# Attention over two graphs: the last group attended in two parts (tiles 0 to 2, tile 3) instead of three, with f32r output products for tiles 0 to 2 and new places in the step loop

## The chip, the cores and the metric

One Trainium2 chip, eight cores, sixteen graphs; each core computes two graphs with all of the weights, and no core waits for another. The metric is device microseconds of the slowest core, as a median of several runs.

## The reference

```python
def reference(x, adj, Wq, Wk, Wv, Wo):          # x (16, 512, 256), adj (16, 512, 512), 8 heads of 32
    q, k, v = heads(x @ Wq), heads(x @ Wk), heads(x @ Wv)
    scores = einsum('bhnd,bhmd->bhnm', q, k) / sqrt(32)
    scores = where(adj.astype(bool)[:, None], scores, -inf)
    out = einsum('bhnm,bhmd->bhnd', softmax(scores), v)   # back to (16, 512, 256)
    return layernorm(x + relu(out) @ Wo)        # over the last axis, eps 1e-5
```

## The kernel before

In this document "graph one" is the loop's b = 0 and "graph two" is b = 1. The 512 nodes of a graph are four tiles of 128. The eight heads are two groups of four (group 0 and group 1). A step is one head and one tile of 128 nodes, so a graph has 32 steps; in graph two, steps 0 to 15 are group 0, steps 16 to 31 group 1, four steps for each tile. So steps 28 to 31 are the last group's tile 3.

Each step goes round four engines. TensorE forms the scores of a tile, `scores` (L311), three steps ahead, in three banks. VectorE masks them and takes the row minimum, `mask_and_min` (L799). ScalarE takes the exponential with its sum, `exp` (L675). TensorE turns the 128x512 result into four 128x128 pieces, `turn` (L336), in two banks. ScalarE (even steps, L685) or VectorE (odd steps, L820) copies that to SBUF, `copy_turned`, two or three steps later in its own queue. A score product waits for the mask of three steps before, and a turn for the copy of two steps before.

Everything else is put between the steps by hand: a line `if s == N:` in each engine's loop says behind which step a piece stands. Each engine runs its queue strictly in the order written and waits on semaphores. The pieces: products for Q, K (L342) and V (L367) in f32r with a high and a low half, three products each; `attend` (L397), the weighted sum of V over one group, four chunks of nodes, in fp32; `spread_rden` (L390), transposes of the widened reciprocals of the softmax sums; `relu` (L860), which multiplies by these; `project_out_whole` (L443), the output products of graph one; `add_residual` (L876), `node_stats` (L881) and `node_mean_var` (L886) on VectorE and four normalisations on GpSimd (L1122) for graph one's LayerNorm. `split_relu` on GpSimd (cast L1078, subtract L1080) makes the two f32r halves of a relu's result.

The last group of graph two has parts of its own, so that its LayerNorm can begin before the last tile is attended. `PARTS` says which tiles a part has. For each part there are `invert_part` on VectorE (L848, L850), which waits for the exponential of the part's last step; `spread_part` (L437) on TensorE; `copy_part_rden` (L717) on ScalarE; `attend_part` (L424) on TensorE, `relu_part` (L867) on VectorE. `project_out_tile` is the output product of one tile: `project_out_base` (L470), three f32r products of group 0, and `project_out_last` (L475), one fp32 product of group 1, straight from the relu. Behind that stand on VectorE `add_tile` (L896), `tile_stats` (L903), `tiles_variance` (L910), `normalise_tile` (L919), and the output DMAs.

Of the kernel before, what the change touches and what calls it, by code (L numbers as in the profile page):

```python
# [25 lines left out]
ALU = mybir.AluOpType  # L26
# [7 lines left out]
def build(nc, x, x_t, adj, wq, wk, wv, wo, out):  # L34
# [15 lines left out]
    PARTS = ((0, 2), (2, 3), (3, 4))  # L50
# [7 lines left out]
    with ExitStack() as ctx:  # L58
# [113 lines left out]
        s_t_relu = sem("s_t_relu")  # L172
        s_t_y = sem("s_t_y")
# [40 lines left out]
        def av_part(p):  # L214

            return (av_ps[:] if p < 2 else sc_ps[:, bank(1, STEPS - 1)])[:, nodes(p)]
# [86 lines left out]
        def _(pe):  # L303
# [104 lines left out]
            def attend_part(p, ms=range(NT)):  # L408

                if ms[0] == 0:  # L410
                    copied(1, GS + HG * PARTS[p][1])
                    if p == 0:

                        pe.wait_ge(s_relu, 3)
                    if p == 1:

                        pe.wait_ge(s_t_relu, 1)
                    if p == 1:

                        pe.wait_ge(s_t_relu, 1)  # L420
# [77 lines left out]
            for b in range(B):  # L498
                first, last = b == 0, b == B - 1
                for s in range(STEPS):  # L500
# [10 lines left out]
                    if first:  # L511
# [8 lines left out]
                        if s == 2:  # L520
# [5 lines left out]
                        if s == 4:  # L526
                            project_v(0, 0, 0, 1)
# [4 lines left out]
                        if s == 9:  # L532
# [22 lines left out]
                        if s == 22:  # L555
# [3 lines left out]
                        if s == 23:  # L559
# [24 lines left out]
                        if s == 29:  # L584
# [5 lines left out]
                    else:  # L590

                        if s == 3:
# [28 lines left out]
                        if s == 17:  # L621
                            project_out_whole(3)

                        if s == 22:
# [8 lines left out]
                        if s == 23:  # L633
                            attend(1, 0, (1,))
                        if s == 23:
                            attend(1, 0, (2,))
                        if s == 23:
# [30 lines left out]
        def _(act):  # L668
# [65 lines left out]
            for b in range(B):  # L734
                first, last = b == 0, b == B - 1
                for s in range(STEPS):
# [5 lines left out]
                    if first:  # L742
                        if s == 0:
                            high_qk(0, 1, work_ps[:, 0, :])
                        if s == 3:
# [7 lines left out]
                        if s == 19:  # L753
                            take_qk(1, 0, work_ps[:, 1, :])
                        if s == 23:
                            take_qk(0, 1, work_ps[:, 0, :])
                        if s == 25:
                            take_qk(1, 1, work_ps[:, 1, :])
                        if s == 25:
                            copy_rden(0, 0)  # L760
                        if s == 31:
                            copy_v(1, 0, 1)
                    else:
                        if s == 7:
# [3 lines left out]
                        if s == 25:  # L768
                            copy_rden(1, 0)
                        if s == 28:  # L770
                            copy_part_rden(0)
                        if s == 31:
                            copy_part_rden(1)
# [4 lines left out]
            copy_part_rden(2)  # L778
# [8 lines left out]
        def _(dve):  # L787
# [168 lines left out]
            for b in range(B):  # L956
                first, last = b == 0, b == B - 1
                for s in range(STEPS):
# [5 lines left out]
                    if first:  # L964
                        if s < NT - 1:
                            first_mask(s + 1)
                        if s == 3:
# [3 lines left out]
                        if s == 20:  # L971
# [3 lines left out]
                    else:  # L975
# [6 lines left out]
                        if s == 20:  # L982
                            add_residual(0)
                        if s == 26:
                            add_residual(1)
                        if s == 26:
                            node_stats(0)
                            node_stats(1)
                        if s == 26:
                            node_stats(2)  # L990
                        if s == 26:
# [3 lines left out]
                        if s == 28:  # L995
                            node_mean_var()
                        if s == 25:
                            invert_part(0)
                        if s == 29:
                            invert_part(1)  # L1000
                        if s == 29:
# [151 lines left out]
```

## Time and profile before

| what | value |
| --- | --- |
| median of 3 runs | 104.35 us (104.17 to 106.14) |
| profiled execution, its own time | 104.58 us |
| its span on the slowest core | 102.4 us |
| cores' spans | 99.8 to 102.4 us |
| granted TensorE clock, slowest core | 1.000 (the others 0.991 to 1.000) |
| busy: TensorE, VectorE, ScalarE, GpSimd | 93.0, 81.8, 76.3, 38.8 us |
| chain that ended last, by engine | TensorE 62%, VectorE 18%, DMA 11% |

A span is from the first to the last instruction of a core; the profiled execution's own time is a little longer. Busy time is the sum of an engine's instructions, not its share of the critical path. The chain is followed back from the last instruction to what released each step, so a piece of it is work that something later waited for.

### The profile page before, as it was taken

The page shows a single profiled execution, that of the slowest core. Times are in us where ns is not written, and L with a number is a line of the kernel's source. Part 1 is how long each engine was busy: PE and PEld are TensorE (multiplying, and loading weights), DVE is VectorE, ACT ScalarE, POOL GpSimd, SP SyncE. Part 2 cuts the span into 40 slices and gives each one's busy share as a digit, 9 for nine tenths or more (in the row PEclk, how much of TensorE's full clock was granted, in tenths as well). Part 3 has the DMA queues.
Part 4 walks back from the last instruction along what each step waited for, and adds up shares of the span by engine and source line. Part 5 has one row for each costly group of instructions (what it writes and reads, how often), then busy time and mean ns, then how long its engine had stood idle before and what let it go on. Part 6 is the DMA issues. An engine that isn't in the chain of part 4 may idle for free.

```text
span 101.7 us, 2153 instructions; the slowest of 8 cores (99.8 to 102.4 us)
## 1 busy us (share of the span) xinstructions
PE 93.0 (91%) x691; PEld 67.4 (66%) x691; DVE 81.8 (80%) x222; ACT 76.3 (75%) x187; POOL 38.8 (38%) x47
## 2 busy tenths in 40 slices
PE   5999783999999999999999999989999999999940
PEld 2354452899788858845999582789975828598810
DVE  2336999799997689935999793999999999986791
ACT  5300378599999999992999899699998975869510
POOL 3000224409930627479999400510002000999100
PEclk9999999999999999999999999999999999999999
DMA  2769689999996940888058840000000006000443
GB/s 23 213 147 295 218 203 218 222 147 326 239 216 202 291 147 6 201 209 208 2 117 209 206 93 1 0 3 0 0 6 0 0 3 203 12 0 0 147 158 108
DMA packets 9322, 12.71 MB, mean 125 GB/s; under 512 B 1120, under 2 KB 4704, under 8 KB 9312
## 3 DMA queue, kind: packets, MB, share of 16 engines
q1 hardware_dynamic: 9168, 12.46, 47.7%
q10 hardware_dynamic: 144, 0.13, 0.4%
q8 instruction: 5, 0.08, 0.3%
q14 instruction: 5, 0.04, 0.1%
HBM read 5.24 MB, written 1.05 MB: 62 GB/s over the span
## 4 chain that ended last, share of the span: by engine, by line
PE 62%; DVE 18%; DMA 11%; SPq 3%; issue 2%; ACT 1%; DVEq 0%
PE tr_ps L336 21%; PE sc_ps L311 12%; PE av_ps L397 11%; DVE probs L799 9%; DMA w_in<-in_L_gnn_Wq 7%; PE work_ps L342 5%; DMA stacks<-qk_parts 5%; DVE probs_t L820 4%; PE work_ps L367 4%; PE av_ps L424 3%; SPq L263 1%; PE work_ps L390 1%; DVE adj_in L919 1%; PE sc_ps L424 1%; SPq L242 1%
## 5 line engine op out<-in xcount | busy, mean ns | idle before, releaser
L675 ACT ACTIVATE probs<-probs,row_min 128x512 f32<-128x512 f32 x64 | 46.2, 724 | 3.9 <-DVE row_min L799 3.7
L799 DVE CUSTOM_DVE_ANT_0 probs<-sc_ps,mask 128x512 f32<-128x512 f32 x63 | 42.6, 686 | 4.5 <-PE sc_ps L311 3.2
L336 PE MATMUL tr_ps<-ident,probs 128*128 128x128 f32 x256 | 38.6, 273 | 1.1 <-DVE probs_t L820 0.6
L336 PEld LDWEIGHTS tr_ps<-ident,probs 128*128 128x128 f32 x256 | 31.1, 140 | 7.7 <-DVE probs_t L820 1.6
L311 PE MATMUL sc_ps<-stacks 96*128 96x512 f32 x60 | 27.3, 455 | 1.5 <-DMA stacks<-qk_parts 1.5
L685 ACT COPY probs_t<-tr_ps 128x512 f32<-128x512 f32 x33 | 19.0, 577 | 6.5 <-PE tr_ps L336 6.1
L820 DVE COPY probs_t<-tr_ps 128x512 f32<-128x512 f32 x31 | 21.3, 686 | 0.4 <-PE tr_ps L336 0.4
L311 PEld LDWEIGHTS sc_ps<-stacks 96*128 96x128 f32 x60 | 11.3, 189 | 7.5 <-DVE row_min L799 4.7
L675 ACT ACTIVATION_READ_ACCUMULATOR probs<-probs,row_min 128x1 f32 x64 | 12.2, 191 | 0.0
L397 PE MATMUL av_ps<-probs_t,v_sb 128*32 128x512 f32 x96 | 11.5, 598 | 0.0
L1055 POOL TENSOR_SCALAR mask<-adj_in 128x512 bf16<-128x512 int32 x4 | 7.7, 1930 | 0.3
L1078 POOL CAST xt_hi<-relu_t 128x512 fp32r<-128x512 f32 x3 | 1.8, 613 | 15.5 <-DVE relu_t L860 15.4
L484 PE MATMUL sc_ps<-warm 128*128 128x512 bf16 x13 | 5.2, 548 | 1.2 <-DVE warm L934 1.2
L1071 POOL COPY rden_t<-rden 128x512 f32<-128x512 f32 x3 | 1.8, 611 | 11.1 <-DVE rden L838 11.0
L1044 POOL CAST qk_parts<-xt_in 128x512 fp32r<-128x512 f32 x4 | 2.4, 611 | 9.1 <-ACT xt_in L703 9.1
L860 DVE SCALAR_TENSOR_TENSOR relu_t<-av_ps,rden_t 128x512 f32<-128x512 f32 x3 | 2.1, 690 | 4.7 <-PE av_ps L397 4.7
L397 PEld LDWEIGHTS av_ps<-probs_t,v_sb 128*32 128x32 f32 x96 | 2.5, 109 | 4.6 <-issue 4.6
L799 DVE DVE_READ_ACCUMULATOR2_ANT row_min<- 128x1 f32 x64 | 5.3, 83 | 0.0
L1046 POOL TENSOR_TENSOR qk_parts<-xt_in,qk_parts 128x512 fp32r<-128x512 f32 x4 | 5.2, 1292 | 0.3
L1031 POOL CAST w_hi<-w_in 128x256 fp32r<-128x256 f32 (+1 forms) x2 | 1.2, 582 | 10.5 <-DMA w_in<-in_L_gnn_Wk 10.5
L367 PE MATMUL work_ps<-w_hi,xt_hi 128*128 128x256 f32 x16 | 5.2, 323 | 0.0
L1122 POOL TENSOR_SCALAR w_in<-v_sb,mean_var,rstd 128x256 f32<-128x256 f32 x4 | 4.9, 1234 | 0.2 <-POOL rstd L1119 0.2
(127 smaller groups left out, 138.2 us busy)
## 6 DMA issues: line engine op xcount, KB each, us to landing
stacks<-qk_parts SPq DMA_DIRECT2D x48, 128.0 KB, 2.5
xt_in<-in_x_t SPq DMA_DIRECT2D x4, 256.0 KB, 4.3
adj_in<-in_adj SPq DMA_DIRECT2D x4, 256.0 KB, 8.7
x_res<-in_x SPq DMA_DIRECT2D x2, 512.0 KB, 5.1
adj_in<-in_adj SPq DMA_DIRECT2D x1, 1024.0 KB, 8.7
out<-w_in SPq DMA_DIRECT2D x1, 512.0 KB, 3.4
out<-adj_in SPq DMA_DIRECT2D x3, 128.0 KB, 1.8
w_in<-in_L_gnn_Wq SPq DMA_DIRECT2D x2, 128.0 KB, 5.0
```

Source lines behind the costliest of these rows:

```text
L311: pe.matmul(sc_ps[:, bank(b, s), :], stacks[:, 0, HG * g + h, cols(t)], stacks[:, 1, HG * g + h, :], start=True, stop=True).then_inc(s_sco ...
L336: last = pe.transpose(tr_ps[:, s % 2, cols(m)], probs[:, s % SLOTS, cols(m)], ident[:])
L342: last = pe.matmul(dst, wp[:, which, c, cols(g)], xp[:, b, c, :], start=(c == 0 and n == 0), stop=(c == DT - 1 and n == 2))
L367: last = pe.matmul(work_ps[:, bank, i * D:(i + 1) * D], xp[:, b, c, cols(t)], wp[:, 2, c, :], start=(n == 0), stop=(n == 3 * DT - 1))
L397: last = pe.matmul(av_ps[h * DK:(h + 1) * DK, :], v_sb[:, b, m, c0:c0 + DK], probs_t[g][:, h, m, :], start=(m == 0), stop=(m == NT - 1))
L484: pe.matmul(sc_ps[:, 0, :], warm[:, :P], warm[:], start=True, stop=True)
L675: act.activation(probs[:, s % SLOTS, :], probs[:, s % SLOTS, :], ACT.Exp, bias=row_min[:, s:s + 1], scale=-1.0, accum_out=den[:, g, HG * t ...
L685: act.copy(probs_t[g][:, h, :, cols(t)], tr_ps[:, s % 2, :].rearrange("p (m n) -> p m n", m=NT)).then_inc(s_copied_a, 1)
L799: start_met(dve.tensor_tensor_reduce(probs[:, s % SLOTS, :], scored(b, s), mask[:, t, :], 1.0, 3.0e38, ALU.add, ALU.min, row_min[:, s:s + ...
L820: dve.tensor_copy(probs_t[g][:, h, :, cols(t)], tr_ps[:, s % 2, :].rearrange("p (m n) -> p m n", m=NT)).then_inc(s_copied_v, 1)
L1046: pool.tensor_tensor(qk_parts[:, g, LOW[which], :], raw[:, which, :], qk_parts[:, g, HIGH[which], :].bitcast(F32), ALU.subtract).then_inc( ...
L1055: start_met(pool.tensor_scalar(mask[:, t, :], adj_in[:, t, :], 0.0, NEG_EDGE, ALU.is_equal, ALU.mult)).then_inc(s_mask, 1)
```

## The change

`PARTS` becomes two parts, tiles 0 to 2 and tile 3. The output products of tiles 0 to 2 use three f32r products of a high and a low half also for group 1, and GpSimd makes these halves of the part in a new `split_part` (a cast and a subtraction over 384 columns). On GpSimd, graph one's LayerNorm comes ahead of the split of group 0's relu and of the new one. The attention of the first part stands behind step 29, and all output products of graph two stand behind the loop, ahead of the last part's transposes and attention. Graph one's residual additions and statistics are at earlier steps, and a number of other pieces change their steps.

```diff
-    PARTS = ((0, 2), (2, 3), (3, 4))
+    PARTS = ((0, 3), (3, 4))
...
-            return (av_ps[:] if p < 2 else sc_ps[:, bank(1, STEPS - 1)])[:, nodes(p)]
+            return (av_ps[:] if p == 0 else sc_ps[:, bank(1, STEPS - 1)])[:, nodes(p)]
...
             def project_out_last(t):
-                pe.wait_ge(s_t_relu, part_of(t) + 1)
-                pe.matmul(y_tile(t), relu_t[:, 1, cols(t)], w_in[:, 3, 1, :], start=False,
-                          stop=True).then_inc(s_t_y, 1)
+                if t == NT - 1:
+                    pe.wait_ge(s_t_relu, part_of(t) + 1)
+                    pe.matmul(y_tile(t), relu_t[:, 1, cols(t)], w_in[:, 3, 1, :], start=False,
+                              stop=True).then_inc(s_t_y, 1)
+                else:
+                    pe.wait_ge(s_t_rlo, part_of(t) + 1)
+                    for n, (rp, wp) in enumerate(((relu_hi, w_hi), (relu_hi, w_lo), (relu_lo, w_hi))):
+                        last = pe.matmul(y_tile(t), rp[:, 1, cols(t)], wp[:, 3, 1, :], start=False, stop=(n == 2))
+                    last.then_inc(s_t_y, 1)
...
# TensorE, graph one: project_v(0, 0, 0, 0) step 2 -> 1, (0, 0, 0, 1) 4 -> 2, (0, 1, 1, 1) 9 -> 7,
#   project_qk(1, 1, 1, ...) 22, 23 -> 21, 22, project_v(1, 1, 0, 0) 29 -> 30
# TensorE, graph two: spread_rden(0, 1) 3 -> 4, project_out_whole(3) 17 -> 15, spread_rden(1, 0) 22 -> 21,
#   attend(1, 0) chunk 1 23 -> 21, chunks 2 and 3 23 -> 24
-                        if s == 24:
+                        if s == 27:
                             pe.wait_ge(s_z, 2)
                             spread_part(0)
-                        if s == 26:
+                        if s == 29:
                             attend_part(0, (0, 1))
-                        if s == 26:
+                        if s == 29:
                             attend_part(0, (2, 3))
-                        if s == 28:
-                            spread_part(1)
-                        if s == 30:
-                            attend_part(1)
-                        if s == 28:
-                            project_out_tile(0)
-                        if s == 30:
-                            project_out_tile(1)
-                        if s == 31:
-                            project_out_tile(2)
-                        if s == 31:
-                            project_out_base(3)
-
-            spread_part(2)
-            attend_part(2)
+
+            project_out_tile(0)
+            project_out_tile(1)
+            project_out_tile(2)
+            project_out_base(3)
+            spread_part(1)
+            attend_part(1)
             pe.wait_ge(s_xres, 32)
...
# ScalarE, graph one: high_qk(1, 1) 3 -> 2, take_qk(1, 0) 19 -> 21, take_qk(0, 1) 23 -> 22,
#   take_qk(1, 1) and copy_rden(0, 0) 25 -> 24, copy_v(1, 0, 1) 31 -> 30
# ScalarE, graph two: copy_v(1, 1, 0) 7 -> 5, copy_rden(1, 0) 25 -> 24, copy_part_rden(0) 28 -> 30
# VectorE, graph one: low_qk(0, 1) 3 -> 2, invert(0, 0) 20 -> 18
# VectorE, graph two: add_residual(0) 20 -> 14, add_residual(1) 26 -> 22, node_stats 26 -> 24, 24, 24, 25,
#   node_mean_var 28 -> 26, invert_part(0) 25 -> 27; relu_part(0) 29 -> behind the loop
...
+            def split_part(p):
+
+                pool.wait_ge(s_t_relu, p + 1)
+                pool.tensor_copy(relu_hi[:, 1, nodes(p)], relu_t[:, 1, nodes(p)]).then_inc(s_t_rhi, 1)
+                pool.wait_ge(s_t_rhi, p + 1)
+                pool.tensor_tensor(relu_lo[:, 1, nodes(p)], relu_t[:, 1, nodes(p)],
+                                   relu_hi[:, 1, nodes(p)].bitcast(F32), ALU.subtract).then_inc(s_t_rlo, 1)
...
             split_relu(1)
             widen(1, 0)
-            pool.wait_ge(s_y, 2)
-            split_relu(2)
-
             pool.wait_ge(s_aggr, NT)
...
+            pool.wait_ge(s_y, 2)
+            split_relu(2)
+            split_part(0)
```

The lines that begin with # stand for hunks that only change the number in an `if s == N:`.

## Rows read from the trace of the kernel before

**Rows 1.** Timeline of TensorE; columns: start us, us, instruction, [idle before <- releaser].
```profile
26.78 0.66 PE L336 MATMUL tr_ps<-ident,probs 128*128 128x128 f32 x4 [0.19 <-DVE probs_t L820]
...
66.99 0.66 PE L336 MATMUL tr_ps<-ident,probs 128*128 128x128 f32 x4 [0.26 <-DVE probs_t L820]
```

**Rows 2.** Chain that ended last, 68 to 78 us; then SyncE's timeline, stack DMAs.
```profile
68.15 0.60 DVE probs_t L820
...
74.35 0.61 DVE probs_t L820
...
77.73 0.99 PE av_ps L397 x8
...
40.18 18.72 SPq L263 DMA_DIRECT2D stacks<-qk_parts  x24
```

**Rows 3.** Chain that ended last, from 75 us on; columns: start us, us, what.
```profile
75.01 0.66 PE tr_ps L336 x4
...
82.05 2.71 PE av_ps L397 x24
84.76 0.43 PE sc_ps L311
85.19 0.44 PE tr_ps L336 x4
...
85.84 0.23 PE sc_ps L311
...
87.19 1.86 PE av_ps L424 x32
...
90.72 0.35 PE sc_ps L470 x3
91.07 0.43 PE sc_ps L475 x2
...
92.40 1.01 PE av_ps L424 x32
93.41 0.55 PE work_ps L470 x3
...
96.10 1.05 PE sc_ps L424 x32
97.25 0.29 DVE relu_t L867
```

**Rows 4.** Timeline of ScalarE: an exponential.
```profile
87.31 0.72 ACT L675 ACTIVATE probs<-probs,row_min 128x512 f32<-128x512 f32 x1 [0.35 <-DVE row_min L799]
```

**Rows 5.** Timeline of VectorE: a mask, a relu, an inversion, statistics.
```profile
13.61 0.42 DVE L808 TENSOR_SCALAR mask<-adj_in 128x512 bf16<-128x512 int32 x1
...
64.42 0.69 DVE L860 SCALAR_TENSOR_TENSOR relu_t<-av_ps,rden_t 128x512 f32<-128x512 f32 x1 [1.77 <-PE av_ps L397]
...
81.82 0.20 DVE L848 RECIPROCAL rden<-den 128x8 f32<-128x8 f32 x1
...
82.05 0.29 DVE L850 COPY rden_t<-rden 128x256 f32<-128x256 f32 x1
...
84.07 1.39 DVE L881 BATCH_NORM_STATS2 stats<-v_sb 128x6 f32<-128x256 f32 x4
```

**Rows 6.** Timeline of GpSimd: casts, a subtraction, graph one's normalisation.
```profile
12.51 0.40 POOL L1093 CAST w_hi<-w_in 128x256 fp32r<-128x256 f32 x1 [1.47 <-DMA w_in<-in_L_gnn_Wv]
...
13.65 0.62 POOL L1093 CAST w_hi<-w_in 128x256 fp32r<-128x256 f32 x1
...
65.25 0.61 POOL L1078 CAST xt_hi<-relu_t 128x512 fp32r<-128x512 f32 x1 [7.46 <-DVE relu_t L860]
65.95 1.29 POOL L1080 TENSOR_TENSOR xt_lo<-relu_t,xt_hi 128x512 fp32r<-128x512 f32 x1
...
88.77 0.24 POOL L1117 TENSOR_SCALAR var_eps<-mean_var 128x4 f32<-128x4 f32 x1
...
90.32 4.89 POOL L1122 TENSOR_SCALAR w_in<-v_sb,mean_var,rstd 128x256 f32<-128x256 f32 x4 [0.18 <-POOL rstd L1119]
```

More of the change, by code:

```diff
@@ L172, in build @@
         s_t_relu = sem("s_t_relu")
+        s_t_rhi = sem("s_t_rhi")
+        s_t_rlo = sem("s_t_rlo")
         s_t_y = sem("s_t_y")
@@ L525, in _ @@
                             project_v(0, 0, 0, 0)
-                        if s == 4:
+                        if s == 2:
                             project_v(0, 0, 0, 1)
@@ L531, in _ @@
                             project_v(0, 1, 1, 0)
-                        if s == 9:
+                        if s == 7:
                             project_v(0, 1, 1, 1)
@@ L583, in _ @@
                             project_v(1, 0, 1, 1)
[L584 removed]
+                        if s == 30:
                             pe.wait_ge(s_rden, 1)
@@ L590, in _ @@
                     else:
-                        if s == 3:
+                        if s == 4:
                             pe.wait_ge(s_vc, 3)
@@ L620, in _ @@
                             project_out_whole(2)
-                        if s == 17:
+                        if s == 15:
                             project_out_whole(3)
-                        if s == 22:
+                        if s == 21:
                             pe.wait_ge(s_z, 1)
@@ L752, in _ @@
                             take_qk(0, 0, work_ps[:, 0, :])
-                        if s == 19:
+                        if s == 21:
                             take_qk(1, 0, work_ps[:, 1, :])
-                        if s == 23:
+                        if s == 22:
                             take_qk(0, 1, work_ps[:, 0, :])
-                        if s == 25:
+                        if s == 24:
                             take_qk(1, 1, work_ps[:, 1, :])
-                        if s == 25:
+                        if s == 24:
                             copy_rden(0, 0)
-                        if s == 31:
+                        if s == 30:
                             copy_v(1, 0, 1)
                     else:
-                        if s == 7:
+                        if s == 5:
                             copy_v(1, 1, 0)
@@ L777, in _ @@
             copy_turned(1, STEPS - 1)
-            copy_part_rden(2)
+            copy_part_rden(1)
             deviation(0)
@@ L981, in _ @@
                             relu(0, 1)
-                        if s == 20:
+                        if s == 14:
                             add_residual(0)
-                        if s == 26:
+                        if s == 22:
                             add_residual(1)
-                        if s == 26:
+                        if s == 24:
                             node_stats(0)
                             node_stats(1)
-                        if s == 26:
+                        if s == 24:
                             node_stats(2)
-                        if s == 26:
+                        if s == 25:
                             node_stats(3)
@@ L994, in _ @@
                             relu(1, 0)
-                        if s == 28:
+                        if s == 26:
                             node_mean_var()
-                        if s == 25:
+                        if s == 27:
                             invert_part(0)
-                        if s == 29:
-                            invert_part(1)
-                        if s == 29:
-                            relu_part(0)
             copy_turned(1, STEPS - 3)
-            relu_part(1)
-            invert_part(2)
+            relu_part(0)
+            invert_part(1)
             add_tile(0)
@@ L1013, in _ @@
             tiles_variance(1)
-            relu_part(2)
+            relu_part(1)
             invert_deviation(0)
```

28 lines of the change are left out of this document (11 added, 17 removed).

## The prediction

> **What bounds the kernel now.** I read the clocks and spans of the cores first: all cores but one show a granted clock of 1.0, so no step below depends on it. Then the chain of work that ended last, then the timeline of each engine around it. In the chain the reader should see three regimes. Up to 26.78 us VectorE ends the waits; the turn that starts there has TensorE idle for 0.19 us before it, ended by a VectorE copy [rows 1]. From then to 66 us TensorE is the chain without a break. From there to the copy at 74.35 it is VectorE again, masks and copies at 0.60 us each [rows 2]; and from the turn at 75.01 to 97.15 every piece of the chain is a TensorE piece that starts where the last one ended [rows 3]. So in the last 22 us TensorE's instructions and any wait put between them set the end, one for one. Behind 97.15 the old chain is the LayerNorm of the last tiles, which starts from the last part's relu at 97.25 [rows 3] and ends the span of 102.4. The change leaves that as it is, so I ask only when the last part's attention ends.
>
> **The change part by part.** First the front, the moves in graph one's loop. The work is the same; what can be won is the TensorE idle before 26.78, because half a value projection moves from step 9 to step 7 and so out of the way behind that wait. TensorE is the chain from there to 66 us, so a gain should last. The row gives 0.19 [rows 1], but the ends of matmuls are modelled: a score product with such a busy time of about 0.47 holds the chain for 0.23 [rows 3], so the true gap is up to 0.43. I take 0.3; bounds 0 and 0.43. The moved low-part subtraction, the takes of raw Q and K, the inversion and the copies only change places within queues that did the same sum. The stack DMAs of graph two start some 2 us later behind the moved take; they went out from 40.18 on, 24 in 18.72 us [rows 2], 0.78 apart, and the first head's products are asked for only at the end of graph one's loop, near 52, so I put that at nothing, and at up to 2 us if that slack were gone.
>
> Next the VectorE stretch of graph two. The first residual addition (0.60 us at VectorE's pace) moves into it, from a place where TensorE bound. Between copies at 68.15 and 74.35 lie 9 instructions of 0.60 [rows 2], 5.4 us of work in 6.2, so 0.8 us is unused by VectorE; it can swallow the addition wholly or not at all. The turn now at 75.01 therefore comes between 0.43 earlier and 0.6 later; I take no shift, the 0.3 from the front being spent here. The fourth whole output product (six matmuls, twice a triple of 0.35, so 0.71 [rows 3]) moves ahead of that turn, into TensorE's waits.
>
> From that turn to the end of the last attend block of the third group (group 0 of graph two), which ended at 84.76 [rows 3]: minus 0.71 for the product; plus 0.23 for a score product and 0.44 for a turn that now come ahead of its end; plus 0.09 and 0.20 because the block is broken into one piece more (a one-chunk piece takes 0.99 against 2.71/3 = 0.90, and the score product behind a piece 0.43 against 0.23) [rows 2, 3]; plus 0.15 for a wait on a copy, as the turn at step 19 now arrives early. Sum +0.40: the block ends at E = 85.16.
>
> Behind E the kernel before has 97.15 - 84.76 = 12.39 us of unbroken TensorE work [rows 3]. The work changes so: -0.87 for the score product behind the block (0.43) and a turn (0.44), already done; attention over 256 and 128 columns (1.86 + 1.01) becomes one over 384. 512 columns cost 24 records in 2.71, which is 3.61 for 32; 384 columns are three quarters of that, 2.71, and 1.86 + 1.01 less 0.13 gives 2.74, which I take: -0.13. Three fp32 output products of 0.43 become three f32r triples of 0.35: -0.24 [rows 3]. The pieces that stand behind an attention, and are 0.2 longer for it (0.55 against 0.35 for a triple), are others but as many less about a quarter of one: -0.05 [rows 3]. Sum -1.29, so 11.10 us of work.
>
> Against this stand three new waits, since fillers leave steps 26 to 28 and steps 28 to 31 and pile up behind step 31. **Wait one**, the turn of step 27. It needs the copy of step 25, which VectorE does at step 28, behind: the relu of group 0 (starts 0.10 after E, as the last relu started 0.10 after its attention, takes 0.61), the exponential of step 27 on ScalarE, which the three-tile inversion now waits for (mask 27 ends about at E; with 0.72 and some 0.1 on either side it ends near E + 0.85 [rows 4]), the inversion (0.20 + 0.29 for two tiles, which overlap a little [rows 5]; 0.50 for three), a mask and the copy: 0.90 + 0.50 + 0.60 + 0.60 + 0.07 = E + 2.67. TensorE has until then 0.43 + 0.44 + 0.24 + 0.44 + 0.23 = 1.78 of work. Wait 0.89. The kernel before shows the same shape in small: relu at 64.42, and a turn at 66.99 that waits on a copy [rows 1, 5]; it was filled at 87 us by the 1.86 us of attention that now moves away. **Wait two**, the turn of step 29, needs the copy of step 27: mask 29, mask 30, copy, 1.80 more, so E + 4.47; TensorE would be there at 2.67 + 0.44 + 0.33 (three transposes, a quarter of a turn each) + 0.23 + 0.44 = E + 4.11. Wait 0.36. Bounds of both together: 0.9, if the exponential is done before the relu, and 1.7, if ScalarE is late by one copy; I take 1.25.
>
> **Wait three**, the first tile's last product. Let A be the end of the three-tile attention. The relu of 384 columns starts at A + 0.10 and takes 0.55 (0.69 for 512 [rows 5], three quarters of it and a fixed part). GpSimd then casts and subtracts 384 columns: casts took 0.40 for 256 and 0.61 for 512, so 0.50; a subtraction 1.29 for 512, of which three quarters are 0.97 and, with a fixed part, 1.02 [rows 6]. With 0.13 from relu to cast (64.42 + 0.69 to 65.25 [rows 5, 6]), 0.08 between the two and 0.08 to TensorE the product starts at A + 2.46. TensorE has two turns and the first base product until then, 0.63 (behind an attention) + 0.44 + 0.36 = 1.43. Wait 1.03, and behind it in TensorE's queue stand all three tiles, the fourth's base, and the last part's transpose and attention, which need none of it. Bounds 0.85 and 1.4. One row bears on the upper one: GpSimd's cast of 128x256 at 13.65 took 0.62 where the one at 12.51 took 0.40, while VectorE ran an SBUF-to-SBUF instruction of 0.42 at 13.61 [rows 5, 6]. The inversion of the last tile does such a copy in the very window of the split. The Trainium skill, page "SBUF — State Buffer", section "SBUF: two separate sides", says that VectorE in a two-port mode and GpSimd lock a shared port pair for whole instructions, and whoever comes second waits; by it the sum behind E would be +1.21, and without it stays at the +0.99 below.
>
> GpSimd's own queue: graph one's normalisation now stands ahead of both splits. It ran from 88.77 to 95.21, 6.44 us [rows 6]. What it waits for, the statistics, moves two steps up. VectorE takes up mask 24 near 79.7 (its score product ends 6.0 us of TensorE work before E, and mask 23 stands between); behind that come three masks and two copies at 0.60, the four statistics (1.39 [rows 5]) and their aggregates, some 0.35: 84.5. So the normalisation ends at 91.0 and the split of group 0, 1.98 later, at 93.0. The first base product wants that at A + 1.07; A is E + 4.47 + 0.44 + 2.74 = E + 7.65, so at 93.9, and GpSimd is wanted for the new part at A + 0.78 = 93.6. So it hides, with about 0.55 to spare. The sooner output DMA of graph one is off the path.
>
> Sum behind E: -1.29 + 0.89 + 0.36 + 1.03 = +0.99. With E itself +0.40: +1.4. The profiled execution took 104.58 with a span of 102.4, so 106.0 by its own measure; the median of the runs shown is 0.23 below it, 104.35, so **105.8**. Adding up the ends of the bounds moderately, this case alone covers 105.0 to 106.7.
>
> **The rivals.** *GpSimd becomes the bound.* If the statistics come more than 0.55 us later than I think, every further 0.1 moves both splits and the end by 0.1. Two steps of VectorE (1.2 to 1.5 us) late gives +0.65 to +0.95 on top: 106.4 to 106.8; at the old place, 88.2, it would be near 109. For it: the 6.44 us sits in front of work on the path. Against: nothing that the statistics need comes late; the fourth output product is done ten steps before. *The waits are covered,* so that it isn't slower: VectorE reaches the copy of step 25 before TensorE wants it. It decides at E + 1.78: the copy would have to end 0.9 us sooner, for instance with relu not waiting for the whole attend block. Then only wait three stays: 11.10 + 1.03 - 12.39 = -0.26, and with the front's 0.43 arriving in full E is +0.0: 104.1 to 104.5. Against it: the small wait at 66.99 shows that exactly this chain of relu, masks and copy does end behind TensorE. *The change doesn't do what it says:* the f32r products save 0.24 only once they run; if they wait as reckoned, this saving is a quarter of its own price. That is inside the forecast.
>
> **How the numbers follow.** The forecast has 0.62, GpSimd as the bound 0.20, covered waits 0.18. The predicted time is the forecast's 105.8. The low end must take in the covered waits with their lucky front, 103.9, the high end the GpSimd case a little beyond two steps, 107.2. About 2% (2.1 us) is what a measurement of this kernel can tell from no change. Slower by over that needs 106.44: a fifth of the forecast's mass (0.12) and two thirds of GpSimd's (0.13), 0.25. Faster than 102.26 needs all waits gone and more: 0.03. The rest 0.72.
>
> **What would show it.** Right: a turn of step 27 that starts 0.7 to 1.2 us after TensorE ran dry with the VectorE copy as what ended it; the three-tile attention in 2.7 us; the first f32r output triple behind an idle TensorE of about 1 us ended by GpSimd; the last part's attention ending near 98.5. Wrong: TensorE unbroken through steps 26 to 29; an attend block of group 0 that ends before 84.5; GpSimd's split starting at once behind the normalisation instead of behind the relu.

## The result, and the profile after

| | kernel before | changed kernel |
| --- | --- | --- |
| median, measured side by side | 105.13 us (4 runs: 104.17, 104.35, 105.92, 106.14) | 106.5 us (4 runs: 106.36, 106.4, 106.61, 117.32) |
| ratio, 95% interval | 1 | 1.0216 [1.0166, 1.0266] |
| profiled execution, span of its slowest core | 102.4 us | 104.3 us |
| mean span of the eight cores | 101.16 us | 103.95 us |
| from VectorE's relu of graph one's group 1 to VectorE's last relu, "the stretch" | 32.79 to 32.83 us | 35.40 to 35.45 us |

The change costs about 2%; at a bound of 2% the interval stands on both sides of it. The forecast was 105.8 us, a change of 1.4%, so it had the sign and not enough of the size; 106.5 lies inside the range of 103.9 to 107.2. The ratio leaves out the executions in a slower state, 117.32 us after (four cores of it at a clock of 0.83 to 0.94) and 105.92 and 106.14 before (over 1.5% above the fastest), and so is not 106.5 / 105.13.

The last line of the table is the measure used below. Whole times hold the start of each core too: before, the slowest core began late (its first mask at 14.16 us, 11.8 to 12.9 on the others; after, 12.2 to 12.8 on all), so the slowest spans differ by 1.9 us and the means by 2.8. The stretch leaves that out: it begins at the relu behind [rows 5] 64.42 and ends at the relu behind [rows 3] 97.25, and agrees within 0.05 us on eight cores. It grew by 2.62. Ahead of it, the relu of group 0 to the relu of group 1 takes 16.81 to 16.84 us in both kernels, and from the last relu to the end of the span it is 5.05 to 5.4 us in both.

The cores' mean clocks are 0.989 to 1.000, and in the 10 us from 86 to 96 all eight cores show 1.00.

What TensorE waited for in the changed kernel; columns: engine, line, releaser: us in total, times, longest. The same view of the kernel before has 0.6 us in 3 times for the copies (on core 0), and no wait on GpSimd's low half.

```profile
PE tr_ps L338 <- DVE probs_t L812: 1.8, 5, 1.0
...
PE sc_ps L477 <- POOL xt_lo L1076: 1.0, 1, 1.0
```

Then TensorE's timeline, the waits by themselves. The first row answers to [rows 1] 26.78; the next three are the turns of steps 17 and 19 and the last piece of the attend block of group 0, which ends at 82.95 + 1.92 = 84.87; the others stand where [rows 3] had unbroken work from 84.76 to 97.15.

```profile
27.31 0.66 PE L338 MATMUL tr_ps<-ident,probs 128*128 128x128 f32 x4 [0.18 <-DVE probs_t L812]
...
74.48 0.60 PE L338 MATMUL tr_ps<-ident,probs 128*128 128x128 f32 x4
...
76.17 0.66 PE L338 MATMUL tr_ps<-ident,probs 128*128 128x128 f32 x4
...
82.95 1.92 PE L399 MATMUL av_ps<-probs_t,v_sb 128*32 128x512 f32 x16
84.80 0.50 PE L313 MATMUL sc_ps<-stacks 96*128 96x512 f32 x1
...
87.66 0.66 PE L338 MATMUL tr_ps<-ident,probs 128*128 128x128 f32 x4 [1.01 <-DVE probs_t L812]
...
89.48 0.65 PE L338 MATMUL tr_ps<-ident,probs 128*128 128x128 f32 x4 [0.16 <-DVE probs_t L812]
90.07 2.79 PE L420 MATMUL av_ps<-probs_t,v_sb 128*32 128x384 f32 x32
...
95.25 0.38 PE L477 MATMUL sc_ps<-w_hi,xt_hi 128*128 128x256 f32 x1 [1.01 <-POOL xt_lo L1076]
95.47 0.28 PE L477 MATMUL sc_ps<-w_lo,xt_hi 128*128 128x256 f32 x1
...
95.70 0.28 PE L466 MATMUL work_ps<-w_hi,xt_hi 128*128 128x256 f32 x1
```

Of the kernel before, the same view has the turn of step 19 here:

```profile
77.12 0.60 PE L336 MATMUL tr_ps<-ident,probs 128*128 128x128 f32 x4
```

In the changed kernel's rows the reader is to see the three waits that the prediction named, in their places: 1.01 at the turn of step 27, 0.16 at that of step 29, 1.01 at the first f32r product. And in its last three rows: a row is 0.28 long, but in a run the next starts 0.12 later (95.47 to 95.70 is two of them), so a run pays that length once, and again behind each wait.

The chain that ended last shows the change of regime; the relu at its head and the one at its foot bound the stretch (98.92 - 63.48 = 35.44). Before, it was TensorE alone from 75.01 on [rows 3]. Now VectorE stands in it from the relu to the copy at 88.82, and GpSimd from 93.61 to 95.25.

```profile
63.48 0.38 DVE relu_t L852
...
85.00 0.47 DVE relu_t L852
...
87.00 0.60 DVE probs_t L812
...
88.82 0.61 DVE probs_t L812
...
89.48 0.65 PE tr_ps L338 x4
90.14 2.76 PE av_ps L420 x32
92.99 0.57 DVE relu_t L859
...
93.61 0.50 POOL xt_hi L1074
...
95.25 0.62 PE sc_ps L477 x3
95.86 0.36 PE work_ps L466 x3
...
98.92 0.29 DVE relu_t L859
```

Last GpSimd's timeline, which answers to [rows 6].

```profile
84.09 0.23 POOL L1110 TENSOR_SCALAR var_eps<-mean_var 128x4 f32<-128x4 f32 x1 [6.46 <-DVE mean_var L878]
...
85.64 4.84 POOL L1115 TENSOR_SCALAR w_in<-v_sb,mean_var,rstd 128x256 f32<-128x256 f32 x4 [0.18 <-POOL rstd L1112]
...
91.12 1.28 POOL L1068 TENSOR_TENSOR xt_lo<-relu_t,xt_hi 128x512 fp32r<-128x512 f32 x1
93.61 0.50 POOL L1074 CAST xt_hi<-relu_t 128x384 fp32r<-128x384 f32 x1 [1.21 <-DVE relu_t L859]
94.20 0.99 POOL L1076 TENSOR_TENSOR xt_lo<-relu_t,xt_hi 128x384 fp32r<-128x384 f32 x1
```

The normalisation begins at 84.1 and ends at 90.5, the split of group 0 ends at 92.4, and GpSimd is then idle for 1.21 us until the relu. It is not the bound.

### The profile page after: what moved, and what is told of

The parts are those of the page before. It is cut to its first block, busy times and chain, and to the rows that moved or that the text cites. A ratio compares the mean times of both kernels' runs of the same rounds, so it can differ in the third digit from the quotient of the medians.

```text
span 104.3 us, 2089 instructions; the slowest of 8 cores (103.3 to 104.3 us)
## 1 busy us (share of the span) xinstructions
PE 93.5 (90%) x662; PEld 66.1 (63%) x662; DVE 82.0 (79%) x219; ACT 76.2 (73%) x186; POOL 41.1 (39%) x49
## 3 DMA queue, kind: packets, MB, share of 16 engines
HBM read 5.24 MB, written 1.05 MB: 60 GB/s over the span
## 4 chain that ended last, share of the span: by engine, by line
PE 57%; SPq 11%; DMA 11%; DVE 11%; issue 4%; ACT 1%; POOLq 1%; POOL 0%; DVEq 0%
PE tr_ps L338 18%; PE av_ps L399 10%; PE sc_ps L313 10%; SPq L265 9%; DMA stacks<-qk_parts 7%; DMA w_in<-in_L_gnn_Wk 5%; PE work_ps L344 4%; DVE probs L791 3%; PE work_ps L439 3%; PE work_ps L369 3%; PE av_ps L420 3%; DVE probs_t L812 2%; SPq L240 1%; PE work_ps L392 1%; DVE adj_in L911 1%
## 5 line engine op out<-in xcount | busy, mean ns | idle before, releaser
L338 PEld LDWEIGHTS tr_ps<-ident,probs 128*128 128x128 f32 x256 | 30.6, 140 | 10.1 <-DVE probs_t L812 3.8
L399 PE MATMUL av_ps<-probs_t,v_sb 128*32 128x512 f32 x96 | 11.8, 599 | 0.0
L369 PE MATMUL work_ps<-w_lo,xt_hi 128*128 128x256 f32 x16 | 4.5, 281 | 0.0
```

Of the source, the lines that this page charges most:

```text
L338: last = pe.transpose(tr_ps[:, s % 2, cols(m)], probs[:, s % SLOTS, cols(m)], ident[:])
L369: last = pe.matmul(work_ps[:, bank, i * D:(i + 1) * D], xp[:, b, c, cols(t)], wp[:, 2, c, :], start=(n == 0), stop=(n == 3 * DT - 1))
L399: last = pe.matmul(av_ps[h * DK:(h + 1) * DK, :], v_sb[:, b, m, c0:c0 + DK], probs_t[g][:, h, m, :], start=(m == 0), stop=(m == NT - 1))
```

## The experiments

The theory is that of the prediction: the front gives 0.3, the end of group 0's attend block (E) moves little, and behind E three waits cost more than the work that is saved. Its rivals: VectorE, not TensorE, sets the pace, so that work taken from TensorE buys nothing; and VectorE is next in line behind any wait that is taken away. Stretches are given for all cores (within 0.05 us of each other, except where said), ratios against the kernel before.

**1. fp32 products back.** From the changed kernel; `split_part` goes too.

```diff
-                    pe.wait_ge(s_t_rlo, part_of(t) + 1)
-                    for n, (rp, wp) in enumerate(((relu_hi, w_hi), (relu_hi, w_lo), (relu_lo, w_hi))):
-                        last = pe.matmul(y_tile(t), rp[:, 1, cols(t)], wp[:, 3, 1, :], ...)
+                pe.wait_ge(s_t_relu, part_of(t) + 1)
+                pe.matmul(y_tile(t), relu_t[:, 1, cols(t)], w_in[:, 3, 1, :], ...)
...
-            split_part(0)
```

> Measure: on one core, VectorE's time from the relu of graph one's group 1 to the relu of the last part; 32.83 us before, 35.44 changed, the same within 0.1 on all cores. The edit puts the fp32 output products back for tiles 0 to 2 and drops the new split on GpSimd. If the third wait (1.01 us, ended by GpSimd) and the slow first piece behind it (0.62 against 0.36) are on the path, they go and three times 0.08 come back: 34.4, and a time about 1.0 us below the changed kernel. If the loss lies in the moved pieces and the wait only takes the place of another, the products cost 0.24 more: 35.4 to 35.7.

Stretch 34.36 us, ratio 1.0136 [1.0011, 1.0262]. TensorE's timeline on its slowest core: the product, now two records, stands directly behind the base product, with no idle.

```profile
94.39 0.28 PE L466 MATMUL sc_ps<-w_hi,xt_lo 128*128 128x256 f32 x1
94.51 0.60 PE L471 MATMUL sc_ps<-w_in,relu_t 128*128 128x256 f32 x2
94.75 0.47 PE L466 MATMUL work_ps<-w_hi,xt_hi 128*128 128x256 f32 x1
```

So the f32r products with their split cost 1.08 us net. The wait of 1.01 and the longer first triple behind it are more than what the cheaper products save.

**2. Base products first,** all four ahead of the first f32r product, to cover the wait.

```diff
-            project_out_tile(0)
-            project_out_tile(1)
-            project_out_tile(2)
-            project_out_base(3)
+            for t in range(NT):
+                project_out_base(t)
+            for t in range(NT - 1):
+                project_out_last(t)
```

> Same measure. The edit puts the four base products (1.43 us on TensorE) ahead of the three last products, into the third wait; nothing is left out. If TensorE alone sets the end there, the wait of 1.01 and its slow first piece go: 34.2. If VectorE is next in line, its adds and statistics of three tiles (about 2.9 us behind the first product, which itself comes only 0.1 us sooner) stand ahead of the last part's relu and hold it: 35.1, most of the gain given back.

Stretch 35.18 us, 0.26 less, ratio 1.0219 [1.0136, 1.0302]. In TensorE's timeline the idle of 1.01 is gone. In VectorE's (slowest core) the last relu stands behind the statistics of tile 2, with no idle before it, and TensorE's last product waits for it instead:

```profile
98.81 0.40 DVE L895 BATCH_NORM_STATS2 stats<-adj_in 128x6 f32<-128x256 f32 x1
99.31 0.18 DVE L902 BATCH_NORM_AGGREGATE mean_var<-stats 128x2 f32<-128x6 f32 x1
99.42 0.29 DVE L859 SCALAR_TENSOR_TENSOR relu_t<-sc_ps,rden_t 128x128 f32<-128x128 f32 x1
```

The first addition still comes only when the f32r product of tile 0 is done, and from there VectorE's chain is as long as before. VectorE was next in line.

**3. The same with the relu sooner,** to take that away: on VectorE the last relu ahead of tile 2's addition and statistics, and tile 3's statistics ahead of the normalisations (beside the edit of 2; the second move is not shown).

```diff
-            add_tile(2)
             tiles_variance(0)
+            relu_part(1)
+            add_tile(2)
             tile_stats(2)
             tiles_variance(1)
-            relu_part(1)
...
```

> The changed kernel with the four base products in the third wait, and VectorE's relu of the last part ahead of tile 2's addition and statistics, and the statistics of tile 3 ahead of the normalisations. Measure as before, and the time from the last relu to the end of the span, 5.1 to 5.4 so far. If VectorE's queue is what took the gain of the kernel with the bases first (35.18): stretch 34.35, but its work now stands behind the relu, so the end comes about 0.6 later after it (5.7): 0.5 us in all. If TensorE is still held by something else: 35.2.

Stretch 34.39 us, 1.05 less than the changed kernel: TensorE's wait three is hidden. But the last relu to the end of the span takes 6.1 to 6.7 us instead of 5.1 to 5.4, and the ratio is 1.0226 [1.0161, 1.029]. The work that was put behind the relu is now in the tail: 1.2 us there on the mean of the cores, where 0.6 was expected, against the 1.05 won.

**4. The split tile by tile,** to shorten wait three instead of hiding it.

```diff
+                for t in range(NT - 1):
-                pool.tensor_copy(relu_hi[:, 1, nodes(p)], relu_t[:, 1, nodes(p)]).then_inc(s_t_rhi, 1)
+                    pool.tensor_copy(relu_hi[:, 1, cols(t)], relu_t[:, 1, cols(t)]).then_inc(s_t_rhi, 1)
...
-                    pe.wait_ge(s_t_rlo, part_of(t) + 1)
+                    pe.wait_ge(s_t_rlo, t + 1)
```

> The changed kernel, with GpSimd's split of the 384 columns made tile by tile (cast and subtraction of 128 columns, three times), and the first output product of a tile waiting for its own tile. The work is the same but for two more pairs of instructions. From casts of 0.40, 0.50 and 0.61 us for 256, 384 and 512 columns and subtractions of 0.99 and 1.28 for 384 and 512, a tile costs 0.30 + 0.41 and two gaps of 0.09, 0.89, so the first tile is ready 0.78 us sooner than the whole part was. Theory one, wait three is the length of the split and each wait has its own restart: the idle ahead of the first product falls from 1.01 to about 0.23, its three matmuls still take 0.62, the third tile waits about 0.1 and restarts once more; the stretch from the relu of graph one's group 1 to the last relu is 34.7 to 35.0 instead of 35.44. Theory two, wait three costs its idle time alone: 34.6. Theory three, VectorE is next in line and holds the last relu whatever the split does: 35.2 as with the base products first.

Stretch 34.79 us, 0.65 less, inside theory one's 34.7 to 35.0 and outside the others. TensorE's timeline:

```profile
95.50 0.39 PE L477 MATMUL sc_ps<-w_hi,xt_hi 128*128 128x256 f32 x1 [0.26 <-POOL xt_lo L1077]
95.72 0.28 PE L477 MATMUL sc_ps<-w_lo,xt_hi 128*128 128x256 f32 x1
...
96.31 0.35 PE L477 MATMUL work_ps<-w_hi,xt_hi 128*128 128x256 f32 x1
96.50 0.28 PE L477 MATMUL work_ps<-w_lo,xt_hi 128*128 128x256 f32 x1
```

The idle fell from 1.01 to 0.26. The first matmul behind the wait still holds its successor for 0.22 instead of 0.12, and that of the second tile for 0.19 without any idle shown. The ratio, 1.0211 [1.0156, 1.0265], doesn't resolve the 0.65; in the profiled execution two cores began late (first mask at 14.2 us).

**5. The three-tile inversion late,** to take it, and the wait for its exponential, out of VectorE's queue ahead of the copy that wait one is for.

```diff
-                        if s == 27:
-                            pe.wait_ge(s_z, 2)
-                            spread_part(0)
                         if s == 29:
                             attend_part(0, (0, 1))
                         if s == 29:
+                            pe.wait_ge(s_z, 2)
+                            spread_part(0)
+                        if s == 29:
                             attend_part(0, (2, 3))
...
-                        if s == 30:
+                        if s == 31:
                             copy_part_rden(0)
...
-                        if s == 27:
+                        if s == 30:
                             invert_part(0)
```

> Same measure. The edit moves VectorE's inversion of part 0 from step 27 behind the copy at step 30, the part's transposes between the two halves of its attention and ScalarE's copy of them to step 31. If the first two waits are VectorE's chain from relu over exponential, inversion, mask and copy, that chain loses 0.5 for the inversion and 0.2 for the exponential: 34.7. If the later reciprocals then hold the part's relu, or the waits have another cause: 35.3 or more.

Stretch 35.33 us, 0.11 less, ratio 1.0225 [1.014, 1.031]. TensorE's timeline, slowest core:

```profile
87.20 0.65 PE L338 MATMUL tr_ps<-ident,probs 128*128 128x128 f32 x4 [0.30 <-DVE probs_t L812]
...
89.03 0.66 PE L338 MATMUL tr_ps<-ident,probs 128*128 128x128 f32 x4 [0.45 <-DVE probs_t L812]
89.61 1.50 PE L420 MATMUL av_ps<-probs_t,v_sb 128*32 128x384 f32 x16
91.04 0.55 PE L433 MATMUL work_ps<-ident,rden_t 128*128 128x128 f32 x3
91.52 1.50 PE L420 MATMUL av_ps<-probs_t,v_sb 128*32 128x384 f32 x16
```

The wait at step 27 fell from 1.01 to 0.30, and the turn of step 29 came 0.70 us sooner behind the relu of group 0. But the three transposes, which had stood ahead of wait two and shortened it for nothing, now split the attention: from its start to the next turn 3.34 instead of 2.71 (90.07 to 92.78). In the changed kernel VectorE's inversion takes 0.72 (85.60 to the mask at 86.32), with no idle before it: the inversion costs wait one its 0.7, the exponential nothing. But the work that comes out of the wait has to be paid elsewhere.

**6. Both cures of 1 and 5,** the transposes behind the attention.

```diff
                         if s == 29:
                             attend_part(0, (2, 3))
+                        if s == 29:
+                            pe.wait_ge(s_z, 2)
+                            spread_part(0)
```

> fp32 products as in the first experiment (34.36), and the inversion of part 0 behind the copy at step 30, its transposes behind the whole part's attention, their copy at step 31. In the earlier kernel with a late inversion the turn of step 29 came 0.71 sooner, but 0.62 was given back by transposes between two halves of the attention. If VectorE's chain is the cause of the first two waits, here only 0.33 for the transposes stands against 0.71: 34.0. If the reciprocals' copy is then late for the part's relu and the product waits for it: 34.4.

Stretch 34.15 to 34.22 us, between the two expectations; ratio 1.0114 [1.0016, 1.0211]. On core 0 the part's relu now waits for ScalarE's copy of the reciprocals and starts 29.72 us behind the relu of group 1, against 29.50 in experiment 1, so it comes later although the attention starts sooner. This is the best version with two parts, and 1.36 us more than the kernel before.

**7. The two parts alone.** From the kernel before: two parts, their places and the tail of the change; fp32 products, all else as before.

```diff
-    PARTS = ((0, 2), (2, 3), (3, 4))
+    PARTS = ((0, 3), (3, 4))
...
-                        if s == 24:
+                        if s == 27:
                             pe.wait_ge(s_z, 2)
                             spread_part(0)
-                        if s == 26:
+                        if s == 29:
                             attend_part(0, (0, 1))
...
-                        if s == 25:
+                        if s == 27:
                             invert_part(0)
```

> Same measure. The kernel before, with the two parts and the tail of the change alone: fp32 products, GpSimd's order, graph one and steps 0 to 26 of graph two as before. If the two parts with their first two waits are the loss and the moved pieces cost little, about 34.2, near the one with fp32 products on the changed kernel. If the moved pieces ahead of step 26 are the loss, about 32.9, as before.

Stretch 34.98 to 35.00 us on five cores, 36.0 to 36.3 on cores 1, 3 and 5; ratio 1.019 [1.0077, 1.0302]. TensorE's timeline on core 0:

```profile
82.84 0.50 PE L311 MATMUL sc_ps<-stacks 96*128 96x512 f32 x1
...
87.12 0.66 PE L336 MATMUL tr_ps<-ident,probs 128*128 128x128 f32 x4 [1.76 <-DVE probs_t L804]
...
89.21 0.66 PE L336 MATMUL tr_ps<-ident,probs 128*128 128x128 f32 x4 [0.42 <-DVE probs_t L804]
```

With E where it was (82.84 - 62.59 = 20.25 us behind the relu of group 1; before 20.26 on core 0, after 21.32), waits one and two are 1.76 and 0.42. The two parts with their places and the tail cost 34.99 - 32.82 = 2.17, more than either expectation had. The rest of the change but for the products, that is the moves ahead of step 27, graph one's and GpSimd's order, gives 0.63 of it back (34.36 in 1). In VectorE's timeline the inversion waits 0.42 for the exponential here, and the aggregates (0.28) stand between the two copies; both are out of the way in the changed kernel. The three other cores belong to the last section.

**8. The moves alone, three parts.** From the kernel before, graph two's moves ahead of step 27: the product, the reciprocals, the chunks of the attend block, the residual additions, the statistics and the aggregates at the steps of the change.

```diff
-                        if s == 17:
+                        if s == 15:
                             project_out_whole(3)
...
-                        if s == 23:
+                        if s == 21:
                             attend(1, 0, (1,))
...
-                        if s == 20:
+                        if s == 14:
                             add_residual(0)
...
-                        if s == 28:
+                        if s == 26:
                             node_mean_var()
```

> The kernel before with its three parts and fp32 products and all of the change's moves in graph two ahead of step 27 (product, residuals, statistics, reciprocals' transposes, attention chunks at 21 and 24). Measure as before. If these moves win only where the two parts leave waits (0.62 between 34.36 and 34.98): about 32.8, as 0.3 for one more break of the attention eats the 0.3 of the product. If they win by themselves: 32.2.

Stretch 33.13 us, ratio 1.0017 [0.9978, 1.0056]. TensorE's timeline on core 0, whose relu of group 1 stands at 63.64: the turn of step 19, and what stands behind E.

```profile
76.33 0.66 PE L336 MATMUL tr_ps<-ident,probs 128*128 128x128 f32 x4
...
84.95 0.44 PE L437 MATMUL work_ps<-ident,rden_t 128*128 128x128 f32 x2
```

E is 1.05 us later (84.95 - 63.64 = 21.31), as in the changed kernel, and less is left behind it. With three parts there is no wait to fill, and the moves cost 0.31, where 0 or a gain of 0.6 was expected.

**9. The product and the first residual addition sooner,** as a pair. The product alone was not run; in the code it doesn't need the addition, which reads the other bank.

```diff
-                        if s == 17:
+                        if s == 15:
                             project_out_whole(3)
...
-                        if s == 20:
+                        if s == 14:
                             add_residual(0)
```

> The kernel before with one pair of moves alone: the fourth whole output product at step 15 instead of 17 and the first residual addition at step 14 instead of 20. Same measure, 32.82 before. If the product falls into TensorE's waits between 67 and 75 us and VectorE has room for the addition: 0.71 less work behind the turn of step 17 and that turn 0.4 later, 32.5. If VectorE's chain is what binds there, its 0.6 comes on top and nothing is won: 32.8 to 33.1.

Stretch 32.86 us, ratio 0.9989 [0.994, 1.0038]: nothing. VectorE's timeline on core 0 (relu of group 1 at 64.13) shows the addition and the copy that the turn of step 19 needs:

```profile
70.46 0.68 DVE L876 TENSOR_TENSOR v_sb<-work_ps,x_res 128x512 f32<-128x512 f32 x1
...
76.08 0.69 DVE L820 COPY probs_t<-tr_ps 128x512 f32<-128x512 f32 x1
```

That copy starts 11.95 us behind the relu; before, 76.09 - 64.42 = 11.67. The turn of step 19 stands at 12.70 behind the relu in both, and at 12.69 in the changed kernel and in 8.

**10. The front alone.** The kernel before with graph one's moves of the change (fourteen step numbers, two shown) and nothing else.

```diff
-                        if s == 9:
+                        if s == 7:
                             project_v(0, 1, 1, 1)
...
-                        if s == 20:
+                        if s == 18:
                             invert(0, 0)
```

> The kernel before, with nothing but the moves of the change in graph one's loop: the value projections at steps 1, 2 and 7, the projections of Q and K and their takes, the low-part subtraction, the inversion and the copies at their new steps. The prediction gave this 0.3 us, bounds 0 and 0.43, for the idle of TensorE ahead of the turn of step 9. If it held, the relu of graph one's group 0 comes 0.3 sooner behind the mask of step 8, 23.85 instead of 24.15 us, and the time falls by 0.3. If VectorE's pace sets that stretch, the idle only moves on to a later turn: 24.15 as before, the stretch from the relu of group 1 to the last relu 32.8 as before, and no change of the time.

Ratio 0.9999 [0.9958, 1.004], stretch 32.80. The mask of step 8 to the relu of group 0 takes 24.15 to 24.21 us on seven of the cores (before, 24.14 to 24.31 on seven; changed kernel, 24.15 to 24.17 on seven). TensorE's timeline on core 0: the wait of 26.78 is gone from the turn of step 9 and stands at the turn of step 11.

```profile
27.20 0.66 PE L336 MATMUL tr_ps<-ident,probs 128*128 128x128 f32 x4 [0.18 <-DVE probs_t L820]
```

From the kernel before over experiment 7 and experiment 1 to the changed kernel the stretch goes 32.82 + 2.17 (two parts) - 0.63 (moves) + 1.08 (f32r and split) = 35.44. These are differences along one path, so they add up whatever the cause; on another path a step has another price, as the moves show (+0.31 in 8). None of the ten is faster than the kernel before.

## Why the prediction was right and where it was wrong

Counted from the relu of group 1, it forecast +1.69 (E +0.40 with the relu 0.30 sooner, so +0.70, and +0.99 behind E). Measured on the two profiled cores: +2.61, of which E +1.05 (84.87 - 63.48 against 84.76 - 64.42) and behind it +1.56. The three waits were there; what failed is the front, put at 0.3 and worth 0, and the size of two terms, E and the sum behind E. Together the sum missed by 0.30 + 0.35 + 0.57 = 1.22. That 106.5 lies only 0.7 above the forecast flatters it, as whole times hold the start of each core too.

- **The front, failed.** The 0.3 did not arrive. The step took the idle before 26.78 as TensorE's to win; VectorE paces that stretch, so the wait went to the next but one turn at the same size (experiment 10). The lower bound, 0, is what came. Core 0 of the changed kernel takes 24.76 from the mask of step 8 to the relu of group 0: there TensorE waited 0.3 for a stack DMA of graph one at 31 us. Core 2 of the kernel before has such a wait too (0.2, 24.63). Graph two's stack DMAs, put at nothing, show no wait.
- **E, mis-sized: +1.05 instead of +0.70.** "Minus 0.71 for the product" and "no shift" of the turn of step 17 did not go together. Counted from the relu of group 1, that turn came 0.41 later (11.00 us behind it instead of 10.59; forecast 0.30), since the wait that was to swallow the product was only 0.19 long, plus its hidden part. From it to the turn of step 19 only 0.42 of the forecast 0.56 was won (1.69 us instead of 2.11): the rest was eaten by the residual addition in VectorE's queue, whose copy sets the turn of step 19. Experiment 9 shows the sum up to there: zero. From that turn to E the forecast had +0.96, and it was 8.70 - 7.64 = +1.06 (76.17 to 84.87 against 77.12 to 84.76).
- **Waits one to three, right in place and cause.** Idle 1.01, 0.16 and 1.01 against 0.89, 0.36 and 1.03. Wait one ends at E + 2.79 (forecast 2.67), wait two at E + 4.61 (4.47). Experiment 1 takes wait three away and 4 shortens it, 5 shortens wait one, 7 lengthens one and two; no run changes wait two alone. That wait one came so close is in part luck. The inversion was to wait for the exponential until E + 0.90, but the exponential was done and VectorE began it right behind the relu, at E + 0.73; and it took 0.72 instead of 0.50.
- **The sum behind E, mis-sized: +1.56 instead of +0.99.** The waits were priced by their idle time, and the piece behind each as if it ran in an unbroken row. For the front the prediction had reckoned with such a hidden part (0.19 shown, up to 0.43 reckoned); for the three waits it left it out. In the chain a turn holds 0.44 in a row and 0.65 behind a wait (89.48), a triple 0.36 and 0.62 (95.25). That is 0.21 + 0.26 = 0.47 on the path; the later ends of waits one and two add 0.14, and the attention and the tail 0.06; the split came 0.11 sooner than reckoned. Together 0.56 of the 0.57. Experiment 4 shows the same price at shorter waits.
- **Three-tile attention and f32r, right.** The attention took 2.76 in the chain (2.74 forecast), and an f32r triple 0.36 in a row, against fp32 0.43.
- **GpSimd as the bound, rightly the lesser case.** Counted from the relu of group 1, the statistics came at 20.61 (forecast 20.38, with the relu at 64.12) and the normalisation was done at 27.00 (26.88); 1.21 us of idle stand ahead of the new split (0.55 forecast), because the part's relu came later. The covered waits did not come either.
- **The shared port.** The cast and the subtraction took 0.50 and 0.99, no longer than reckoned; VectorE's copy of 128 columns beside them took 0.53, where the kernel of experiment 1, without the split, shows 0.23; beside the shorter cast of experiment 4 (0.29) it took 0.32, so it ends 0.09 behind the cast in both. The Trainium skill, page "SBUF — State Buffer", section "SBUF: two separate sides", lets the second comer wait; GpSimd's cast came first (93.61 against 93.67), so this agrees, and the +1.21 that the prediction gave by that page did not come, because the engine that paid was off the path. In wait one VectorE pays on the path: the inversion's copy of 384 columns, begun at 85.86 beside GpSimd's first normalisation (85.64 to 86.86), took 0.54 on core 0, against 0.36 in experiment 7, where the normalisation comes later. It did not wait for the end of that instruction, so here the trace does not show the whole rule, and the cause of the 0.18 is not isolated.

VectorE's timeline of the changed kernel, the two copies:

```profile
85.86 0.54 DVE L842 COPY rden_t<-rden 128x384 f32<-128x384 f32 x1
...
93.67 0.53 DVE L842 COPY rden_t<-rden 128x128 f32<-128x128 f32 x1
```

And of the kernel of experiment 1, the copy of 128 columns:

```profile
94.11 0.23 DVE L836 COPY rden_t<-rden 128x128 f32<-128x128 f32 x1
```

## What to carry to other kernels

A filler that leaves a stretch where TensorE was unbroken can turn into waits there, as here: ask for every turn or product which copy it needs and what stands ahead of that copy, and price a wait as its idle plus the longer first piece behind it (0.21 and 0.26 us here). Count the worth of work moved into another engine's slack at the next point where the two engines meet (nothing in experiment 9); and look who is next in line before a wait is taken away (VectorE in 2 and 10). Cheaper instructions that need an operand prepared on another engine are judged by when that operand is ready: here three products saved about 0.2 us and waited 1.0 us for it.

## What the runs showed of the hardware that was not expected

The clock. In experiment 7, TensorE idled for 1.76 to 1.77 us at the turn of step 27 on cores that then went two ways. Core 0 kept a granted clock of 1.00 from 84 to 96 us. Core 1's timeline and windows (columns: window, its length, busy us of TensorE, weight loads, VectorE, ScalarE and GpSimd with counts, granted clock, DMA share, GB/s):

```profile
86.82 1.10 PE L336 MATMUL tr_ps<-ident,probs 128*128 128x128 f32 x4 [1.77 <-DVE probs_t L804]
```

```profile
86.00:87.00 1.00, 0.18 (x1) 0.18 (x2) 1.00 (x8) 0.80 (x3) 0.68 (x1) 0.93 0.00 0
87.00:90.00 3.00, 3.00 (x14) 2.82 (x14) 2.55 (x8) 2.12 (x7) 2.47 (x3) 0.50 0.01 3
90.00:92.00 2.00, 2.00 (x24) 0.97 (x26) 0.69 (x1) 1.98 (x5) 2.00 (x3) 0.93 0.03 8
```

For 3 us and a little more behind the wait the clock is 0.50, the 1.2 GHz level of the two, and the turn takes 1.10 instead of 0.66. Cores 3 and 5 show 0.50 for about as long, but only from some 1.3 us behind the start of that turn: there it takes 0.66, and the turn of step 29 takes 1.11 and 1.12. The stretches of the three are 1.0 to 1.3 us longer than the other five's, so a wait of this size cost some cores over half as much again. In the changed kernel, with 1.01 us of idle at that turn, no core shows it; what decides between cores with the same idle stays open.
